# Reordered and merged transfers, and context values projected before the scan, in a gated Mamba, mixture and attention block

## The diff under test

Six edits, in the order of the diff. (1) The queue reads the fourth C row before the second store and no longer after it and the down weights; from then on the C row of a unit is issued in the step of its B row, one step earlier in the order than before. (2) The down weights go in 11 pieces, one for each step, and PE waits for them at the first down matmul. (3) The rows of maxima go by one transfer and no longer by three. (4) The context values are projected in the prologue, into four PSUM banks, and copied out there by DVE (one bank) and ACT (three), and no longer by PE and ACT between the first and the second batch. (5) The first half of the row maxima is spread over the gate and up steps 4 to 10 of the last batch (before: 3 to 10). (6) The second half of the last attention's turned keys is copied by DVE and no longer by ACT.

```diff
-MAX0 = 3
+EARLY = {4: (0, 2), 5: (2, 4), 6: (4, 6), 7: (6, 8), 8: (8, 10), 9: (10, 13), 10: (13, 16)}
 ...
         def m_loaded(u):
-            return 48 * (u // RING + 1)
+            return 16 * (u // RING + 1)
+        value_bank = (0, 6, 7, 4)
 ...
             load_b(BCR)
+            load_c(BCR)
             store_bc(1)
-            load(downT, "downT", "ld_down")
 ...
             for i in range(BCR + 1, SCANS):
                 load_b(i)
-                load_c(i - 1)
+                load_c(i)
+                if i - BCR - 1 < NF:
+                    f = i - BCR - 1
+                    sp.dma_start(downT[:, f, :], d["downT"][:, f, :]).then_inc(S("ld_down"), 16)
 ...
-            load_c(SCANS - 1)
 ...
             def load_m(u):
                 sp.wait_ge(S("m_copied"), u + 1)
-                for c in range(3):
-                    sp.dma_start(qs[u % RING][ROWS1 + c:ROWS1 + 1 + c, :, :], mrow[16 * c:16 * c + 16, u % 2, :])\
-                      .then_inc(S(f"m_slot{u % RING}"), 16)
+                sp.dma_start(qs[u % RING][ROWS1:ROWS1 + 3, :, :], mrow[:, u % 2, :])\
+                  .then_inc(S(f"m_slot{u % RING}"), 16)
 ...
             def load_m2(b):
                 sp.wait_ge(S("m_copied"), UNITS + b + 1)
-                for c in range(3):
-                    sp.dma_start(qx2[b][16 + c:17 + c, :, :], mrow[16 * c:16 * c + 16, b % 2, :])\
-                      .then_inc(S(f"m_slot{b}"), 16)
+                sp.dma_start(qx2[b][16:19, :, :], mrow[:, b % 2, :]).then_inc(S(f"m_slot{b}"), 16)
 ...
             x_dbl(0)
             dt_pre(0)
+            def ctx_values(n):
+                for t in range(2 * n, 2 * n + 2):
+                    m = pe.matmul(psum[:, value_bank[n], C * (t % 2):C * (t % 2) + C], ctxT[:, P * t:P * t + P], wv,
+                                  start=True, stop=True)
+                m.then_inc(S("values"), 1)
+            pe.wait_ge(S("ld_kv"), 16 * 6)
+            ctx_values(0)
+            pe.wait_ge(S("dtpre_read"), 4)
+            ctx_values(1)
+            ctx_values(2)
+            ctx_values(3)
             x_dbl(1)
 ...
             add_state(PAIRS - 1)
-            for j in (10, 11):
-                ctx_job(j)
+            ctx_job(10)
             turn_y(0)
-            for j in (12, 13):
-                ctx_job(j)
+            ctx_job(11)
+            ctx_job(12)
             add_input(1)
-            for j in (14, 15):
-                ctx_job(j)
+            ctx_job(13)
             turn_first(0)
-            for j in (16, 17):
-                ctx_job(j)
             pe.wait_ge(S("ld_late"), 16 * 7)
-            pe.wait_ge(S("aux_read"), 18)
+            pe.wait_ge(S("aux_read"), 14)
 ...
                 if t == 0:
                     pe.wait_ge(S("gu_done"), NF * (q + 1))
+                    if q == 0:
+                        pe.wait_ge(S("ld_down"), 16 * NF)
 ...
-            pe.wait_ge(S("ld_down"), 16)
             for q in range(3):
 ...
-                if f >= MAX0:
-                    for n in range(2 * (f - MAX0), 2 * (f - MAX0) + 2):
+                if f in EARLY:
+                    for n in range(*EARLY[f]):
                         early_maxima(n)
 ...
-            decay(0)
-            decay(1)
             act.wait_ge(S("ld_kv"), 16 * 6)
             for k in range(2):
                 m = act.activation(diagD[:, k, :], ident[:, :], ACT.Copy, scale=Dp[:, k:k + 1])
             m.then_inc(S("diagD_ready"), 1)
+            act.wait_ge(S("value0_read"), 1)
+            decay(0)
+            decay(1)
+            for n in (3, 1, 2):
+                act.wait_ge(S("values"), n + 1)
+                act.activation(values_of(n), bank(value_bank[n]).rearrange("p (t h e) -> p t h e", t=2, h=H1),
+                               ACT.Copy).then_inc(S("values_read"), 1)
 ...
             decay(PAIRS + 1)
-            for j in (10, 11):
-                aux_out(j)
-            for j in (12, 13):
-                aux_out(j)
+            aux_out(10)
+            aux_out(11)
             rstd_first(0)
             normalise(0)
-            for j in (14, 15):
-                aux_out(j)
+            aux_out(12)
             n1_out(0)
-            for j in (16, 17):
-                aux_out(j)
+            aux_out(13)
 ...
                 act.activation(ks2[:, hs], bank(at), ACT.Copy).then_inc(S("ks_out"), 1)
-                act.activation(kx2[0:19, hs], psum[0:19, at + 1, :], ACT.Copy).then_inc(S("ks_out"), 1)
 ...
             convolve(1, 1)
+            v.wait_ge(S("values"), 1)
+            v.wait_ge(S("vaug_ones"), 1)
+            v.tensor_copy(values_of(0), bank(value_bank[0]).rearrange("p (t h e) -> p t h e", t=2, h=H1))\
+             .then_inc(S("value0_read"), 1)
 ...
+            def keys_rest(half, at):
+                v.wait_ge(S("ks_turned"), half + 1)
+                v.tensor_copy(kx2[0:19, 512 * half:512 * half + 512], psum[0:19, at + 1, :]).then_inc(S("kx_out"), 1)
 ...
+                if p == 9:
+                    keys_rest(half, 0)
```

More of the change, by code:

```diff
@@ L272, in side_place, with values_of @@
             return (0, 8 * (s - 8) + i - 1) if s < 11 else (1, 8 * (s - 11) + i)
+        def values_of(n):
+            return vaug[:, 2 * n:2 * n + 2, :, 0:D1]
         def y_bank(q):
@@ L542, in ctx_job @@
                         m = pe.transpose(psum[0:8, 6 + j % 2, P * (t % 4):P * (t % 4) + P], trig[:, t, :], ident[:, :])
-                elif j < 14:
+                else:
                     if j == 10:
@@ L547, in ctx_job @@
                     m = pe.matmul(o, ecs[:, (j - 10) // 2, :], csT[:, 512 * c:512 * c + 512], start=True, stop=True)
[L548 to L552, removed]
                 m.then_inc(S("aux_done"), 1)
@@ L589, in _ @@
             pe.wait_ge(S("diagD_ready"), 1)
+            pe.wait_ge(S("values_read"), 1)
             add_input(0)
@@ L595, in _ @@
                 if i == 1:
+                    pe.wait_ge(S("values_read"), 3)
                     dt_pre(1)
@@ L909, in ready2 @@
             def ready2(b):
-                pe.wait_ge(S("ks_out"), 2 * (b // 2) + 2)
+                pe.wait_ge(S("ks_out"), b // 2 + 1)
+                pe.wait_ge(S("kx_out"), b // 2 + 1)
                 pe.wait_ge(S(f"q_slot{b}"), 48 * (UNITS // RING) + 64)
```

## What the kernel has to compute

```python
x = x + tanh(g_xattn[0]) * mamba(ctx_1024, layernorm(x))     # scan below: 16 states, 256 channels, 256 steps, 4 batches
x = x + tanh(g_ffn[0])   * moe(layernorm(x))                 # 8 experts of 176, top 2, weights by softmax
x = x + tanh(g_xattn[1]) * cross(layernorm(x), ctx_1024)     # 32 heads of 8, rotary positions, softmax over 256
x = x + tanh(g_ffn[1])   * top1_attention(layernorm(x))      # 16 heads of 16, causal, keys and values by top-1 head

def step(state, inp):                 # mamba
    d, b, c, u = inp
    state = state * exp(d[..., None] * A) + (d * u)[..., None] * b[:, None, :]
    y = einsum('bdn,bn->bd', state, c)

k, v = split(ctx @ Wkv, 2, axis=-1)   # cross: v needs only ctx and the right half of Wkv
out = einsum('end,ne->nd', einsum('enf,edf->end', silu(g) * u, down_proj), tw)   # moe
```

## Baseline

| what | value |
|---|---|
| time before, median of 3 | 519.17 us (517.27 to 519.21) |
| profiled execution: its time, its span | 518.38 us, 516.1 us |
| PE busy | 455.4 us (88%) |
| DVE busy | 365.6 us (71%) |
| ACT busy | 273.9 us (53%) |
| POOL busy | 202.4 us (39%) |
| mean granted TensorE clock | 0.964 of full speed |
| HBM traffic over the span | 106 GB/s |
| POOL weighing of hidden rows (L1473), 38 instructions | 728 ns each; 19.6 us idle before them, 19.5 us of it until transfers from `twd` |

### One profiled run, no edit

One profiled execution on the slowest core, in us unless ns is written; L12 is line 12 of the kernel. 1 busy time (PEld: TensorE's weight loads), 2 busy tenths in 40 slices (PEclk: granted clock), 3 DMA queues, 4 the chain that ended last, 5 costly groups with the idle time before them and its releaser, 6 DMA issues. The chain is left out here.

```text
span 516.1 us, 7904 instructions
## 1 busy us (share of the span) xinstructions
PE 455.4 (88%) x2808; PEld 287.5 (56%) x2808; DVE 365.6 (71%) x661; ACT 273.9 (53%) x523; POOL 202.4 (39%) x234
## 2 busy tenths in 40 slices
PE   4258899899999999998998989999998979987995
PEld 1023356558756867686775455556664556453553
DVE  4797976998799899672787677777637764556522
ACT  3987867448466474241206567767655314252363
POOL 3435934999669935605424380111120110201010
PEclk9759979999999999998999999999999999999898
DMA  9927621464255326775676145540019400490011
GB/s 254 221 76 268 179 82 42 123 176 133 68 151 179 94 51 205 250 190 94 148 178 93 46 110 95 95 95 3 4 36 146 67 2 3 99 148 3 1 44 41
DMA packets 63710, 55.36 MB, mean 107 GB/s; under 512 B 6332, under 2 KB 52268, under 8 KB 63532
## 3 DMA queue, kind: packets, MB, share of 16 engines
q1 hardware_dynamic: 62808, 54.84, 43.4%
q10 hardware_dynamic: 864, 0.03, 0.1%
HBM read 45.48 MB, written 9.08 MB: 106 GB/s over the span
## 5 line engine op out<-in xcount | busy, mean ns | idle before, releaser
L1693 DVE TENSOR_REDUCE mx<-psum 128x2 f32<-128x512 f32 (+1 forms) x192 | 116.6, 642 | 48.7 <-PE psum L688 24.1
L1361 ACT ACTIVATE area<-psum 128x1024 f32<-128x1024 f32 x96 | 90.8, 953 | 69.2 <-PE psum L938 40.7
L1428 POOL TENSOR_TENSOR area<-area 128x1024 f32<-128x1024 f32 x31 | 73.9, 2389 | 45.5 <-DVE psum L1608 25.6
L648 PE MATMUL psum<-xnT,area 128*128 128x256 f32 x352 | 83.1, 384 | 1.1 <-DVE area L1742 1.1
L648 PEld LDWEIGHTS psum<-xnT,area 128*128 128x128 f32 x352 | 66.5, 193 | 17.5 <-issue 7.7
L1608 DVE TENSOR_TENSOR_SCAN psum<-psum,area 128x1024 f32<-128x1024 f32 x32 | 73.3, 2290 | 1.7 <-POOL area L1428 0.9
L558 PE MATMUL psum<-heads_w,ident 128*128 128x512 f32 x128 | 62.5, 611 | 7.0 <-DVE heads_w L1613 7.0
L1496 POOL TENSOR_SCALAR mr<-mx 128x32 f32<-128x32 f32 x12 | 2.9, 242 | 154.2 <-issue 92.4
L688 PE MATMUL psum<-area 72*128 72x256 bf16 x256 | 47.6, 275 | 7.1 <-DMA area<-qd 4.1
L1127 ACT ACTIVATE psum<-area,negA 128x255 f32<-128x255 f32 x128 | 53.1, 462 | 0.0
L666 PE MATMUL psum<-area 128*128 128x256 f32 x176 | 42.4, 380 | 0.5 <-DVE area L1744 0.5
(11 more groups left out here) (234 smaller groups left out, 708.0 us busy)
## 6 DMA issues: line engine op xcount, KB each, us to landing
area<-bcd SPq DMA_DIRECT2D x64, 256.0 KB, 3.6
kd<-parts SPq DMA_DIRECT2D x18, 256.0 KB, 3.8
area<-kd SPq DMA_DIRECT2D x8, 576.0 KB
area<-qd SPq DMA_DIRECT2D x24, 192.0 KB
area<-q2d SPq DMA_DIRECT2D x8, 384.0 KB
area<-twd SPq DMA_DIRECT2D x14, 128.0 KB, 3.3
qd<-parts SPq DMA_DIRECT2D x12, 128.0 KB, 4.6
q2d<-parts SPq DMA_DIRECT2D x12, 128.0 KB
```

What stands on the lines that cost most here:

```text
L648: m = pe.matmul(psum[:, 6 + g % 2, L * n:L * n + L], gate_up_w[:, 4 * f + 2 * n + k, :], xnT[:, k, L * q:L * q + L], start=(k == 0), stop= ...
L1361: act.activation(Pb[2 * (g % 2) + kt][:, 0:2 * wide].rearrange("p (a b) -> p a b", a=2), psum[:, 2 + 2 * kt:4 + 2 * kt, 0:wide], ACT.Exp, ...
L1428: pool.tensor_tensor(dBu[i % 2], w[i // PAIRS].unsqueeze(1).to_broadcast([P, 2, 2, L]), Bs[i % BCR].unsqueeze(2).to_broadcast([P, 2, 2, L] ...
L1693: v.tensor_reduce(mx[:, u % 2, qt, h:h + 2], psum[:, jj, 0:2 * w].rearrange("p (j k) -> p j k", j=2), AX.X, ALU.max).then_inc(S("max"), 1)
```

## Timing with the edit

Change in run time: +1.5%.

The changed kernel takes 528.76 us (median of 6 runs, 523.18 to 533.38), the kernel before beside it 518.22 us (514.26 to 519.38). The ratio is 1.0146, with a 95% interval of 1.0079 to 1.0212: slower, by an amount whose interval reaches to both sides of 2%. (The ratio leaves disturbed executions out, the medians do not.) The profiled execution took 523.18 us, its span is 521.3 us against 516.1 us.

A forecast was written before the change was run, and what follows sets the result against it. DVE was taken to set the pace in the first batch, with PE dense between the gains. The terms summed to 9.8 us, about 1 us of it let be lost on the way, giving 510.3 us (506.0 to 516.0).

The forecast's parts named there:

- the longer wait of the C rows: In the queue, each C row waits for a later product, so expert weights come one unit later; not in the sum.
- the strongest way to the other side: Late expert weights: POOL's weighing holds feeds and down matmuls by 4 us in three batches, about 522 us; slower 0.08.
- The row of 19.5 us: POOL's wait for the expert weights in the kernel before, cited as 19.5 us already.
- The fourth C row ahead of the second store, with the down weights in pieces: First batch: removes 2.5 us of idle before the fourth product and 0.5 us of the next scan, 3.0 us.
- The router freed of the context values: Start of the mixture: the router no longer waits for the context copies, saving DVE 3.2 us before its logits.
- The prologue: The moved copies of context values fall into idle time of DVE and ACT: nothing lost.
- That early gains pass through: After the early gains, PE is dense, so they should reach the end, with about 1 us lost on the way.
- the row maxima begun one gate and up step later: Before the first row maxima: one step more hides about 1.5 of the 4.1 us PE waits for queries.
- the maxima written by one transfer: Two issues fewer, about 0.6 us each, take some 1.5 of the 2.5 us of waits for maxima.
- the split key copy: Copy of the last attention's turned keys: splitting it takes 0.6 of 1.4 us.

## Afterwards

### Why the prediction was wrong

The prediction was 510.3 us (506.0 to 516.0); the kernel became slower, 1.0146 of the kernel before (1.0079 to 1.0212), and its profiled execution took 523.18 us against 518.38 us.

**The main cause.** One queue issues all transfers, in order. The change issues the C row of each scan unit one step earlier, and a C row waits for a scan product, which frees its buffer. So the queue stands in that wait one unit longer before it comes to the weights of the experts. In the kernel before they began to load at 97.52 us in the first mixture; in the changed kernel they began at 100.96 us, although the engines were about 4 us ahead. GpSimd weighs the hidden rows with them and in the same program makes the input products of the scan, so its next product came late and the scan waited for GpSimd: 9.6 us in all against 0.9 us. Between the last gate and up step of a batch and the next router (the matmuls that begin the next batch's mixture) the kernel lost 2.73, 3.67 and 2.23 us, 8.6 us together. With the C rows put back and everything else of the change in place, the kernel took 0.9946 of the time before (0.9900 to 0.9992) and lost nothing in these stretches. With the C rows early and nothing else of the change, it took 1.0250 (1.0186 to 1.0314) and lost 8.9 us there. With the C rows early but the expert weights moved ahead of them in each step, the loss in these stretches was gone as well. So the cause is shown from both sides, and it is the place of the expert weights behind the C row. The Trainium skill states, on the page DMA: Bandwidth & Descriptors, section Anatomy of one DMA — SWDGE (gpsimd) path, that a wait on a semaphore is held by the issuing sequencer ahead of the dispatch and not by the DMA engines; the trace agrees, with the C row issued at 98.27 us, 0.03 us behind the end of its product, and the store of the expert weights only behind it, at 98.64 us.

**The step that failed.** The sum of the prediction put the longer wait of the C rows at nothing; it measured 8.6 us. The prediction named this chain itself, as the strongest way to the other side, with a price of 4 us in each of three batches and a time of 522 us, and gave slower a chance of 0.08 without a reason for so small a one. The mechanism was right, the price somewhat high (2.9 us a batch), and the weight wrong. That 522 us lie near the profiled 523.18 us is in part luck: they also hold 9.8 us of gains, of which most did not come. What would have decided it stood in the trace of the kernel before. There the C row ahead of the first expert weights waited for a product that ended at 94.73 us, and the product one unit later ended at 102.24 us, 7.5 us behind it. The first six loads were issued by 100.18 us and landed about 3 us later, some 5.5 us before GpSimd weighed with them at 108.68 us; behind the weighing GpSimd's input product ended at 112.41 us and the scan that reads it began at 112.50 us, 0.1 us of slack. From these an estimate is that the scan would wait some 2 us in the first mixture; it waited 2.76 us. The row of 19.5 us in which GpSimd already waited for these weights was a weaker sign than it looks: 15.7 of them lie behind the last input product of the scan and none in the first mixture.

**The first batch: right in the sum.** The fourth C row ahead of the second store, with the down weights in pieces, was to give 3.0 us and gave 2.3 (the gating of the first batch began at 63.69 and no longer at 66.00 us); 0.69 us came back as a wait of the next scan for ScalarE. The router freed of the context values was to give 3.2 us more, and VectorE read its logits 6.48 us earlier in all, against 6.2 predicted, so one term was 0.7 us short and the other 1.0 us over. The prologue cost nothing: the first scan began at 32.75 us, before at 32.73.

**That early gains pass through: wrong here too.** The prediction took the early gains to reach the end, since PE is dense, and let about 1 us of 9.8 be lost. Of 6.48 us at the logits 4.0 us were left at the last gate and up step of that batch. TensorE's clock was granted at half from about 69 to 79 us, and the router and the first gate and up step lie in that stretch now: the step's eight matmuls took 3.76 us and no longer 1.97, the four of a scan sum behind them 2.92 us and no longer 1.88. So the second step began 6.31 us behind the first and no longer 3.53, and VectorE waited 2.80 us for its gate. In the kernel before a stretch at half clock ended at about 76 us, before the router. With the C rows put back it lasted from about 68 to 81 us, and of a router 5.7 us earlier 2.2 us were left at the last step. This is read from traces; no run took the clock away.

**The tail: mis-sized.** The last three terms (the row maxima begun one gate and up step later, the maxima written by one transfer, the split key copy) were to give 3.6 us. From the router of the fourth batch to the end, a stretch that holds all three, the kernel before takes 289.8 us, the changed one 290.3 and the one with the C rows put back 288.8: 1.0 us gained with the loss out. The one transfer cut PE's wait for maxima from 2.5 to 1.8 us (1.5 expected). The wait for the first queries stayed at 4.1 and 4.0 us; with the C rows put back it was 3.4 us and with the expert weights ahead of the C row 1.6 us, so it moves with the loss, and what the one step more gives by itself stays open. The key copy's 1.4 us went, but the matmuls behind it waited 2.2 us for other queries.

So even with the loss taken out the change was worth 0.5% and not the 1.7% predicted.

### What to carry to other kernels

In a queue that issues in order, moving one transfer ahead moves its wait ahead of everything behind it: before such a move, list the transfers that follow in the same step, and read three times in the trace: when the product awaited before and the next one end, when those transfers land, and how much slack their user has. An engine that serves two chains (here GpSimd, weighing and scan inputs) passes a late transfer of one on to the other. A rival that can be worked out so should not be priced as a remote chance. The sum of a row's waits does not decide it: of the 19.5 us here only 3.8 stood where an input product followed.

### What the runs showed of the hardware that was not expected

TensorE's clock fell to its lower level, 1.2 GHz, in stretches of several microseconds in which the engine was mostly busy. Such stretches are part of what the mean clock of 0.96 holds; around the first router, first in the kernel before, then in the kernel after, then with the C rows put back (us, busy us and instructions of PE, PEld, DVE, ACT and POOL, granted clock, DMA share, GB/s):

```profile
66.00:68.00 2.00, 2.00 (x6) 0.75 (x7) 0.69 (x1) 2.00 (x6) 1.01 (x1) 1.00 0.15 44
68.00:70.00 2.00, 2.00 (x7) 0.98 (x6) 1.47 (x3) 1.07 (x3) 0.00 (x0) 0.85 0.56 129
70.00:72.00 2.00, 2.00 (x4) 0.77 (x3) 1.97 (x4) 0.89 (x4) 0.00 (x0) 0.50 0.00 0
72.00:74.00 2.00, 2.00 (x6) 1.56 (x6) 1.97 (x3) 1.90 (x6) 1.36 (x1) 0.50 0.00 0
74.00:76.00 2.00, 2.00 (x7) 1.56 (x6) 1.97 (x2) 0.60 (x2) 0.99 (x1) 0.50 0.33 113
76.00:78.00 2.00, 2.00 (x12) 1.78 (x11) 1.21 (x1) 1.26 (x3) 0.00 (x0) 0.95 0.48 150
```

```profile
69.00:79.00 10.00, 8.78 (x24) 6.16 (x24) 8.36 (x22) 6.36 (x13) 7.00 (x3) 0.50 0.39 131
```

```profile
68.00:81.00 13.00, 11.78 (x29) 7.39 (x28) 9.80 (x23) 7.50 (x17) 7.01 (x3) 0.50 0.28 91
```

In the kernel before PE was busy for 2.00 of 2.00 us before the fall and all through it. What ran ahead of the fall in all three were matmuls with only 8 rows of contraction (the rotary tables), with transposes among them and, in the kernel after, the four that add the scan's input; whether they are the reason was not tried. The Trainium skill's page TensorE: Matmul & The Clock Gate, section Part 1: The HAM clock gate, gives the clock two levels, half and full; the rows agree, with 0.50 and 1.00 and, where a row takes in a change, values between them. Why the engine got the lower one while busy, no run here shows.
